# Spreading the next tile's transposes over a tile's products in a recommender tower, and moving the three dense layers among them

## The chip, the cores and the metric

One core of one Trainium2 chip runs the kernel. The metric is the device time of one execution in microseconds (us), as the median of several runs. The profile is of one more execution, with an own time and a span (first to last instruction).

## The reference

For a batch of 512 rows, 26 embedding rows of 128 numbers are looked up by the row's ids, one from each table. With the row's dense vector they make 27 vectors. The pair products are concatenated with the dense vector and go through three dense layers:

```
e  = stack([tbl_f[ids[:, f]] for f in range(26)])          # 512 x 26 x 128
sd = einsum('bfd,bd->bf', e, dense)                        # 26 products with the dense vector
ss = einsum('bfd,bgd->bfg', e, e)                          # 325 pairs of the upper triangle are kept
z  = concatenate([dense, sd, pairs(ss)])
h  = concatenate([z, dense])                               # 607 columns
h  = maximum(h @ W_top1 + b_top1, 0)                       # 512
h  = maximum(h @ W_top2 + b_top2, 0)                       # 256
y  = h @ W_top3                                            # 1
```

## The kernel before

The batch is cut into NT = 4 tiles of 128 rows. Everything is float32, and each written matmul of that type shows as two in the profile (a transpose as one).

A first stage, which the change doesn't touch, selects the rows of eight tables by matmuls with one-hot matrices, for all four tiles at once, while GpSimd (POOL) gathers the rows of the other eighteen tables by indirect DMAs, 18 for each tile, in the order of the tiles, into `vecs` (L300). The transposes of tile 0 are done in that stage.

Then come the four tiles. The steps of a tile t, on TensorE (PE) and on the two engines that empty its PSUM banks (VectorE, DVE, for e = 0 and ScalarE, ACT, for e = 1):

- `transposes(t, groups)`: the gathered vectors, in six groups of 4, 4, 4, 4, 2 and 1, are transposed into `tp` (PE L509, 19 transposes in a tile). Group g uses bank g % 2, so a bank's next group waits for the copy of its last one (`tp_copied`), and for its gathers (`gathered`). DVE copies the even groups, ACT the odd ones, to `vecsT` and `denseT` (L314, L317, L321).
- `products(t)`: 64 matmuls that make the pair products of two rows each, into the four banks of `gram` (PE L520, 128 in the profile). It waits for all transposes' copies of its tile, and for `gram_copied` of the tile before, since the tiles share `gram`.
- the Z copies (`products` of the copying engines, L333): 16 copies on DVE and 16 on ACT bring `gram` into `Z`, of which there are two (the second lies in `Wdb`).
- `layer1(t)`: 4 matmuls of the dense part (L533, 8 in the profile), 16 of the pairs with `Wz` (L539, 32 in the profile), which wait for the Z copies. Then a relu on both engines into `h1` (L361 on DVE, L429 on ACT).
- `layer2(t)` (L550, 16 in the profile) with a relu into `h2`, `layer3(t)` (L557, 4 in the profile), and a copy of the result to `y` (L400). The output goes out by one DMA at the end.

Each engine carries out its steps strictly in the order in which they are written. PE's is:

```
products(0)  transposes(1, all)  products(1)  layer1(0)
transposes(2, [0, 1])  layer2(0)  transposes(2, [2, 3])  layer3(0)  transposes(2, [4, 5])
products(2)  layer1(1)  transposes(3, [0, 1])  layer2(1)  layer3(1)  layer1(2)
transposes(3, [2, 3, 4, 5])  products(3)  layer2(2)  layer1(3)  layer3(2)  layer2(3)  layer3(3)
```

On DVE and ACT the Z copies of tile 0 are written ahead of the copies of the transposes of tile 1.

Of the kernel before, what the change touches and what calls it, by code (L numbers as in the profile page):

```python
# [11 lines left out]
P = 128  # L12
# [3 lines left out]
def dlrm_tower_kernel(nc, dense, ids, tables, W1, b1, W2, b2, W3, out):  # L16
# [3 lines left out]
    NT = B // P  # L20
    N1 = W1.shape[1]
    N2 = W2.shape[1]
    N1T, N2T = N1 // P, N2 // P
    ZC = 4
# [13 lines left out]
    NM = P // GS  # L38
# [26 lines left out]
    NG = len(GROUPS)  # L65
# [20 lines left out]
    with ExitStack() as ctx:  # L86
# [109 lines left out]
        SETUP_GROUPS = [[], [], [0, 1], [2], [3], [4], [5]] + [[]] * (NPK - 7)  # L196

        def wz_parts():  # L200

# [102 lines left out]
        def copy_out(e, eng, copy, relu):  # L304

            def transposes(t, groups):
                for g in groups:
                    if g % 2 != e:
                        continue  # L310
                    eng.wait_ge(tp_full[e], GPE * t + g // 2 + 1)
                    bank = tp[:, e, :]
                    if g == 0:
                        copy(denseT[:, t, :].rearrange("d (j m) -> d j m", j=GS),  # L314
                             bank[:, 0:P].rearrange("d (m j) -> d j m", j=GS))
                    for n, v0, nv in runs(GROUPS[g]):
                        last = copy(vecsT[:, t, :, v0:v0 + nv],  # L317
                                    bank[:, n * P:(n + nv) * P].rearrange("d (v b) -> d b v", v=nv))
                        lo, hi = max(v0, DUP), min(v0 + nv, DUP + ND)
                        if lo < hi:  # L320
                            last = copy(vecsT[:, t, :, NV + lo - DUP:NV + hi - DUP],  # L321
                                        bank[:, (n + lo - v0) * P:(n + hi - v0) * P].rearrange(
                                            "d (v b) -> d b v", v=hi - lo))
                    last.then_inc(tp_copied[e], 1)

            def products(t):
                eng.wait_ge(gram_full, t + 1)

                def fill(j, k, n_rows, c0):

                    src = gram[QUAD * j:QUAD * j + n_rows, :, :].rearrange("r a (q x) -> r x (a q)", x=PITCH)
                    c = j % SM * NV + c0
                    return copy(Z[t % 2][QUAD * k:QUAD * k + n_rows, :, NM * j:NM * (j + 1)], src[:, c:c + ZC, :])  # L333

                for j in (2 * e, 2 * e + 1):
                    for k in range(4):
                        last = fill(j, k, QUAD, QUADS[k][2])
                    last.then_inc(lower_filled[e], 1)
                for j in (2 * e, 2 * e + 1):

                    eng.wait_ge(lower_filled[e], 2 * t + j - 2 * e + 1)
                    for k in range(4):
                        last = fill(j, k, *QUADS[k][:2])
                last.then_inc(gram_copied[e], 1)

            def layer1(t):
                eng.wait_ge(l1_full[e], t + 1)
                for n in (2 * e, 2 * e + 1):
                    last = relu(h1[:, n, :], mlp[:, e, (n % 2) * P:(n % 2 + 1) * P], cols[:, n:n + 1])
                last.then_inc(h1_ready[e], 1)  # L350

            def layer2(t):
                eng.wait_ge(l2_full[e], t + 1)
                relu(h2[:, e, :], l2_acc[t][e], cols[:, N1T + e:N1T + e + 1]).then_inc(h2_ready[e], 1)

            return transposes, products, layer1, layer2

        @block.vector
        def _(dve):
# [67 lines left out]
        def _(act):  # L427
# [47 lines left out]
            transposes(0, SETUP_GROUPS[NPK - 1])  # L475
            act.wait_ge(cols_ready, 1)

            products(0)
# [10 lines left out]
            layer2(1)  # L489
            layer1(2)  # L490
            transposes(3, [2, 3, 4, 5])
            products(3)
            layer2(2)
            layer1(3)
# [3 lines left out]
        def _(pe):  # L498
# [13 lines left out]
            def products(t):  # L512
                for e in range(2):
                    pe.wait_ge(tp_copied[e], GPE * (t + 1))
                    if t:
                        pe.wait_ge(gram_copied[e], t)
                for m in range(NM):
# [6 lines left out]
                last.then_inc(gram_full, 1)  # L524

            def layer1(t):
                seen = min(t, NT - 2)
                if seen:

                    pe.wait_ge(y_copied, seen)  # L530
                    pe.wait_ge(h2_ready[1], seen)
                for n in range(N1T):
                    nc.tensor.matmul(mlp[:, n // 2, (n % 2) * P:(n % 2 + 1) * P], Wda[:, n * P:(n + 1) * P],  # L533
                                     denseT[:, t, :], start=(n % 2 == 0), stop=False, skip_group_check=True)
                for e in range(2):
                    pe.wait_ge(gram_copied[e], t + 1)
                for n in range(N1T):
                    for g in range(ZC):
                        last = nc.tensor.matmul(mlp[:, n // 2, (n % 2) * P:(n % 2 + 1) * P],  # L539
                                                Wz[:, g, n * P:(n + 1) * P], Z[t % 2][:, g, :], start=False,  # L540
                                                stop=(g == ZC - 1), skip_group_check=True)
                    if n % 2:
                        last.then_inc(l1_full[n // 2], 1)

            def layer2(t):
                for e in range(N2T):
                    for n in range(N1T):
                        if e == 0 and n % 2 == 0:
                            pe.wait_ge(h1_ready[n // 2], t + 1)
                        last = nc.tensor.matmul(l2_acc[t][e], W2s[:, n, e * P:(e + 1) * P], h1[:, n, :],  # L550
                                                start=(n == 0), stop=(n == N1T - 1))
# [67 lines left out]
            pe.wait_ge(placed, NPK)  # L619
            pe.wait_ge(pad_zeroed, 1)  # L620

            products(0)
            transposes(1, range(NG))
# [4 lines left out]
            transposes(2, [0, 1])  # L628
            layer2(0)
            transposes(2, [2, 3])  # L630
            layer3(0)
            transposes(2, [4, 5])
            products(2)
            layer1(1)
            transposes(3, [0, 1])
            layer2(1)
            layer3(1)
            layer1(2)
            transposes(3, [2, 3, 4, 5])
# [29 lines left out]
```

## Time and profile before

| what | value |
|---|---|
| median of 3 runs | 129.96 us (129.26 to 130.37) |
| profiled execution, own time | 128.68 us |
| its span | 126.9 us |
| mean granted TensorE clock | 0.946 of 2.4 GHz |
| busy in the span: PE / DVE / ACT / POOL | 84% / 63% / 52% / 55% |

The profiled execution's own time is 1.78 us over its span, and 1.28 us under the median of the runs. A busy share is a mean over both stages; a clock of 1.00 is 2.4 GHz, one of 0.50 is 1.2 GHz.

### The profile page before, as it was taken

What the parts mean: (1) busy time and instruction counts of PE and PEld (TensorE: products, weight loads), DVE (VectorE), ACT (ScalarE), POOL (GpSimd) and SP (SyncE); (2) the same over time, 40 slices, a digit from 0 to 9 for tenths busy, and PEclk for the clock granted to TensorE, in tenths of its full rate; (3) what the DMA queues carried; (4) which work ended last, traced back from release to release, by engine and by line L of the source; (5) the groups of instructions that cost most, each with busy time, mean ns of one, the idle gap of its engine ahead of it and who ended that gap; (6) DMA issues with size and microseconds to landing.
All of it is one profiled execution on the core that took longest, in us unless ns stands there. A gap on an engine that the chain in (4) does not pass through costs nothing.

```text
span 126.9 us, 2597 instructions
## 1 busy us (share of the span) xinstructions
PE 107.1 (84%) x998; PEld 85.5 (67%) x998; DVE 79.9 (63%) x188; ACT 66.3 (52%) x151; POOL 69.2 (55%) x82
## 2 busy tenths in 40 slices
PE   0679999999999999969309799997999896994993
PEld 0256766686557676649206799986999594984981
DVE  6596999996999999910893007962299114086121
ACT  7194959699729696430872107752295105085011
POOL 4877777787878787777778787878710000000000
PEclk9999999999999999999985559999999999999599
DMA  3999999995365221212112221212110000000000
GB/s 66 291 249 237 236 276 224 234 216 129 118 185 138 63 68 41 62 48 61 53 50 57 52 62 47 62 41 67 41 47 0 0 0 3 5 0 0 5 0 1
DMA packets 5079, 11.21 MB, mean 88 GB/s; under 512 B 1805, under 2 KB 2325, under 8 KB 5018
## 3 DMA queue, kind: packets, MB, share of 16 engines
q1 hardware_dynamic: 2762, 6.32, 19.9%
q0 software_dynamic: 2304, 4.72, 15.0%
q8 instruction: 8, 0.13, 0.4%
q14 instruction: 5, 0.04, 0.1%
HBM read 11.03 MB, written 0.00 MB: 87 GB/s over the span
## 4 chain that ended last, share of the span: by engine, by line
PE 54%; DVE 30%; issue 8%; DMA 3%; ACT 2%; SPq 1%; ACTq 0%
DVE onehot L383 14%; PE mlp L539 13%; PE gram L520 11%; PE mlp L600 7%; PE tp L509 6%; PE mlp L550 5%; DVE vecsT L317 4%; DVE Wdb L333 4%; DVE Z L333 4%; DMA table<-in_tbl_dram 3%; PE mlp L609 3%; DVE tab_lo L387 3%; PE mlp L533 3%; PE gram L584 2%; PE gram L573 2%
## 5 line engine op out<-in xcount | busy, mean ns | idle before, releaser
L300 POOL DMA_INDIRECT vecs<-in_tbl_dram,ids_all x72 | 68.1, 946 | 22.8 <-issue 21.7
L383 DVE TENSOR_SCALAR onehot<-gram,row_no 125x512 fp32r<-125x512 f32 x49 | 32.9, 741 | 2.9 <-PE gram L573 2.9
L600 PE MATMUL mlp<-onehot,tab_hi 125*128 125x512 f32 x66 | 20.3, 433 | 0.9 <-DVE onehot L383 0.6
L520 PE MATMUL gram<-vecsT 128*64 128x54 f32 x512 | 18.2, 240 | 3.2 <-ACT vecsT L317 2.1
L520 PEld LDWEIGHTS gram<-vecsT 128*64 128x64 f32 x512 | 17.8, 155 | 4.2 <-DVE vecsT L317 2.6
L600 PEld LDWEIGHTS mlp<-onehot,tab_hi 125*128 125x128 f32 x66 | 12.9, 204 | 7.3 <-DVE onehot L383 4.7
L609 PE MATMUL mlp<-onehot,tab_lo 125*128 125x512 f32 x66 | 17.1, 402 | 0.0
L509 PE MATMUL tp<-ident,vecs 128*128 128x128 f32 x72 | 11.8, 299 | 5.9 <-DVE vecsT L321 5.2
L333 DVE COPY Wdb<-gram 32x128 f32<-32x128 f32 (+3 forms) x32 | 9.0, 283 | 11.8 <-PE gram L520 11.3
L333 DVE COPY Z<-gram 32x128 f32<-32x128 f32 (+3 forms) x32 | 9.0, 283 | 11.0 <-issue 6.2
L453 ACT ACTIVATE onehot<-gram,row_neg 125x512 fp32r<-125x512 f32 x17 | 10.7, 686 | 9.7 <-PE gram L576 9.7
L609 PEld LDWEIGHTS mlp<-onehot,tab_lo 125*128 125x128 f32 x66 | 11.8, 188 | 4.4 <-DVE tab_lo L387 1.8
L509 PEld LDWEIGHTS tp<-ident,vecs 128*128 128x128 f32 x72 | 9.1, 152 | 8.1 <-DVE vecsT L321 5.4
L333 ACT COPY Wdb<-gram 32x128 f32<-32x128 f32 (+3 forms) x32 | 8.3, 258 | 11.3 <-PE gram L520 10.9
L333 ACT COPY Z<-gram 32x128 f32<-32x128 f32 (+3 forms) x32 | 8.3, 258 | 8.8 <-PE gram L520 4.2
L317 DVE COPY vecsT<-tp 128x256 f32<-128x256 f32 (+1 forms) x24 | 9.1, 429 | 5.2 <-PE tp L509 5.1
L429 ACT ACTIVATE h<-mlp,cols 128x128 f32<-128x128 f32 x11 | 3.6, 365 | 15.9 <-PE mlp L539 11.9
L387 DVE TENSOR_TENSOR tab_lo<-table,gram 125x512 fp32r<-125x512 f32 (+1 forms) x17 | 10.6, 662 | 1.1 <-PE gram L584 1.1
L539 PE MATMUL mlp<-Wdb,Wz 128*128 128x128 f32 x64 | 9.2, 313 | 2.0 <-DVE Wdb L333 2.0
L539 PEld LDWEIGHTS mlp<-Wdb,Wz 128*128 128x128 f32 x64 | 8.9, 227 | 2.2 <-DVE Wdb L333 2.2
L317 ACT COPY vecsT<-tp 128x128 f32<-128x128 f32 (+2 forms) x16 | 7.5, 518 | 5.5 <-PE tp L509 5.5
L463 ACT COPY vecsT<-mlp 128x512 f32<-128x512 f32 x8 | 8.7, 1086 | 3.1 <-PE mlp L609 3.1
(51 smaller groups left out, 102.1 us busy)
## 6 DMA issues: line engine op xcount, KB each, us to landing
table<-in_tbl_dram SPq DMA_DIRECT2D x7, 448.0 KB
vecs<-in_tbl_dram,ids_all POOLq DMA_INDIRECT x72, 2.5
table<-in_tbl_dram SPq DMA_DIRECT2D x1, 560.0 KB
W2s<-in_W_top_dram SPq DMA_DIRECT2D x1, 512.0 KB
Wz<-in_W_top_dram SPq DMA_DIRECT2D x25, 16.0 KB
table<-in_tbl_dram SPq DMA_DIRECT2D x7, 52.0 KB
dense_sb<-in_r_dense_features_dram SPq DMA_DIRECT2D x1, 256.0 KB, 4.5
Wda<-in_W_top_dram SPq DMA_DIRECT2D x1, 256.0 KB, 11.6
```

The lines of the kernel that those rows point to most:

```text
L300: nc.gpsimd.indirect_dma_start(vecs[:, t % SLOTS, AT[v], :], None, tables[v - 1], bass.IndirectOffsetOnAxis(ids_all[:, t, v - 1:v], 0)).th ...
L317: last = copy(vecsT[:, t, :, v0:v0 + nv], bank[:, n * P:(n + nv) * P].rearrange("d (v b) -> d b v", v=nv))
L333: return copy(Z[t % 2][QUAD * k:QUAD * k + n_rows, :, NM * j:NM * (j + 1)], src[:, c:c + ZC, :])
L383: nc.vector.tensor_scalar(onehot[:, u % 2, r, :], wanted_dve, row_no[RS[u]][0:KP, r:r + 1], None, ALU.is_equal).then_inc(onehot_dve, 1)
L387: nc.vector.tensor_tensor(tab_lo[:, u % 2, r:r1], table[:, u % TB, r:r1], passed[(chunks(u) + n) % 2][:, 0:r1 - r], ALU.subtract).then_inc ...
L453: nc.scalar.activation(onehot[:, u % 2, r, :], wanted_act, ACT.Abs, bias=row_neg[RS[u]][0:KP, r:r + 1]).then_inc(apart_ready, 1)
L463: nc.scalar.copy(vecsT[:, :, :, picks[u]], mlp[:, u % 2, :].rearrange("d (t b) -> d t b", b=P)).then_inc(placed, 1)
L509: last = nc.tensor.transpose(tp[:, e, n * P:(n + 1) * P], src, ident[:])
L520: last = nc.tensor.matmul(gram[CT * i:CT * (i + 1), m // MB, o:o + GC], vecsT[:, t, b:b + SM, :].rearrange("d b v -> d (b v)"), vecsT[:, t ...
L539: last = nc.tensor.matmul(mlp[:, n // 2, (n % 2) * P:(n % 2 + 1) * P], Wz[:, g, n * P:(n + 1) * P], Z[t % 2][:, g, :], start=False, stop=( ...
L600: nc.tensor.matmul(mlp[:, u % 2, :], tab_hi[:, u % 2, r, :], onehot[:, u % 2, r, :], start=(r == 0), stop=False)
L609: last = nc.tensor.matmul(mlp[:, u % 2, :], tab_lo[:, u % 2, r, :], onehot[:, u % 2, r, :], start=False, stop=(r == RS[u] - 1))
```

## The change

On PE the steps are cut finer and put in another order:

- The transposes of a tile t + 1 no longer follow `products(t)`: for t = 0 and 1 they stand in three portions, ahead of `products(t)` and amid it, which is cut at 12 and 24 of its 32 steps (`M1`, `M2`). Those of tile 3 are spread over the steps from `products(2)` to the second layer-1 part of tile 2. The copying engines take the copies of the transposes ahead of the Z copies accordingly.
- Layer 1 is cut into `layer1_dense` and `layer1_pairs`. The dense part of tile 0 and two groups of transposes stand between `products(0)` and `products(1)`, the pairs of tile 0 between `products(1)` and `products(2)`, while tile 1's Z copies run. The dense part of tile 3 goes to `tp` instead of `mlp`.
- `layer2(0)` and `layer3(0)` stand amid `products(2)`.
- `idle(bank, n)` is new: n matmuls (2n in the profile) whose result nobody reads, 12 ahead of `products(1)` and 8 ahead of the pairs of tile 3.

The diff, first of PE, then the new function, DVE's order and the accumulators:

```diff
-            products(0)
-            transposes(1, range(NG))
-            products(1)
+            transposes(1, [0, 1])
+            products(0, 0, M1)
+            transposes(1, [2, 3])
+            products(0, M1, M2)
+            transposes(1, [4, 5])
+            products(0, M2, NM)
+            layer1_dense(0)
+            transposes(2, [0, 1])
+            idle(mlp[:, 1, :], 12)
+            products(1, 0, M1)
+            transposes(2, [2, 3])
+            products(1, M1, M2)
+            transposes(2, [4, 5])
+            products(1, M2, NM)
             pe.wait_ge(wz_loaded, 16 * len(wz_parts()))
             pe.wait_ge(w2_loaded, 16)
-            layer1(0)
-            transposes(2, [0, 1])
+            layer1_pairs(0, range(N1T))
+            transposes(3, [0])
+            products(2, 0, M1)
             layer2(0)
-            transposes(2, [2, 3])
+            products(2, M1, M2)
             layer3(0)
-            transposes(2, [4, 5])
-            products(2)
-            layer1(1)
-            transposes(3, [0, 1])
+            products(2, M2, NM)
+            layer1_dense(1)
+            layer1_pairs(1, range(N1T))
+            transposes(3, [1, 2])
             layer2(1)
+            transposes(3, [3])
             layer3(1)
-            layer1(2)
-            transposes(3, [2, 3, 4, 5])
-            products(3)
+            layer1_dense(2)
+            layer1_pairs(2, [0, 1])
+            transposes(3, [4, 5])
+            layer1_pairs(2, [2, 3])
+            products(3, 0, NM)
+            layer1_dense(3)
             layer2(2)
-            layer1(3)
+            idle(tp[:, 1, :], 8)
+            layer1_pairs(3, range(N1T))
             layer3(2)
             layer2(3)
             layer3(3)
...
+            def idle(bank, n):
+                for _ in range(n):
+                    nc.tensor.matmul(bank[:, 3 * P:4 * P], ident[:], ident[:], start=False, stop=True,
+                                     skip_group_check=True)
...
+            transposes(1, range(NG))
             products(0)
-            transposes(1, range(NG))
+            transposes(2, range(NG))
             products(1)
             layer1(0)
-            transposes(2, [0, 1])
+            transposes(3, [0])
             layer2(0)
-            transposes(2, [2, 3])
             layer3(0)
-            transposes(2, [4, 5])
             products(2)
             layer1(1)
-            transposes(3, [0, 1])
+            transposes(3, [2])
             layer2(1)
             layer3(1)
+            transposes(3, [4])
             layer1(2)
-            transposes(3, [2, 3, 4, 5])
             products(3)
...
-        l2_acc = [[tp[:, e, 0:P] if t == NT - 2 else mlp[:, e, 2 * P:3 * P] for e in range(2)] for t in range(NT)]
-        l3_acc = [tp[0:1, 0, P:2 * P] if t == NT - 2 else mlp[0:1, 0, 3 * P:4 * P] for t in range(NT)]
+        l1_acc = [[(tp if t == NT - 1 else mlp)[:, n // 2, n % 2 * P:(n % 2 + 1) * P] for n in range(N1T)]
+                  for t in range(NT)]
+        l2_acc = [mlp[:, e, 2 * P:3 * P] for e in range(2)]
+        l3_acc = [gram[0:1, 0, 0:P] if t == NT - 2 else mlp[0:1, 0, 3 * P:4 * P] for t in range(NT)]
```

ACT's order is changed in the same way: its copies of tile 1's transposes ahead of `products(0)`, of tile 2's ahead of `products(1)`, and those of tile 3 in two portions, [1] after `layer1(1)` and [3, 5] after `layer2(1)`.

## Rows read from the trace of the kernel before

**Rows 1.** The page: PE's busy line, and its granted clock in 40 slices

```profile
PE 107.1 (84%) x998; PEld 85.5 (67%) x998; DVE 79.9 (63%) x188; ACT 66.3 (52%) x151; POOL 69.2 (55%) x82
...
PEclk9999999999999999999985559999999999999599
```

**Rows 2.** The chain that ended last: start us, us, what; from 54 us on

```profile
54.25 6.19 issue
...
65.23 0.29 DVE denseT L314
...
66.35 0.22 DVE vecsT L321
...
70.51 6.34 PE gram L520 x128
76.85 1.09 PE mlp L533 x8
77.94 3.57 PE mlp L539 x32
81.51 0.87 PE tp L509 x8
82.38 2.02 PE mlp L550 x16
...
85.83 0.57 PE tp L509 x3
...
87.09 3.94 PE gram L520 x128
...
92.12 3.57 PE mlp L539 x32
...
99.87 1.16 PE mlp L533 x8
...
107.28 3.96 PE gram L520 x128
...
116.09 5.47 PE mlp L539 x32
121.55 0.53 PE tp L557 x4
```

**Rows 3.** Stretches: engines' busy time, then granted clock, DMA share, GB/s

```profile
61.40:65.50 4.10, 0.02 (x1) 0.00 (x0) 3.87 (x15) 3.91 (x15) 2.97 (x4) 1.00 0.17 48
65.50:66.00 0.50, 0.00 (x0) 0.00 (x0) 0.50 (x3) 0.30 (x2) 0.50 (x1) 0.59 0.43 115
...
75.50:76.00 0.50, 0.50 (x18) 0.50 (x16) 0.00 (x0) 0.00 (x0) 0.50 (x1) 0.67 0.51 131
104.40:107.20 2.80, 1.63 (x13) 1.17 (x12) 1.33 (x4) 1.73 (x5) 0.00 (x0) 1.00 0.00 0
...
114.10:116.00 1.90, 0.00 (x1) 0.00 (x0) 1.82 (x7) 1.81 (x7) 0.00 (x0) 1.00 0.00 0
116.50:117.00 0.50, 0.50 (x6) 0.50 (x5) 0.00 (x0) 0.00 (x0) 0.00 (x0) 0.80 0.00 0
120.00:120.50 0.50, 0.50 (x6) 0.50 (x6) 0.00 (x0) 0.00 (x0) 0.00 (x0) 0.79 0.00 0
```

**Rows 4.** Timeline, all engines: start us, us, instructions, idle before

```profile
56.45 3.94 PE L520 MATMUL gram<-vecsT 128*64 128x54 f32 x128 [1.15 <-issue]
...
60.44 4.76 DVE L333 COPY Z<-gram 32x128 f32<-32x128 f32 x16 [6.19 <-issue]
...
66.61 3.24 PE L509 MATMUL tp<-ident,vecs 128*128 128x128 f32 x11 [5.19 <-DVE vecsT L321]
...
69.11 0.94 POOL L300 DMA_INDIRECT vecs<-in_tbl_dram,ids_all  x1 [0.30 <-issue]
...
91.59 0.94 POOL L300 DMA_INDIRECT vecs<-in_tbl_dram,ids_all  x1 [0.30 <-issue]
...
91.96 3.74 PE L539 MATMUL mlp<-Wdb,Wz 128*128 128x128 f32 x32
...
100.86 3.74 PE L539 MATMUL mlp<-Z,Wz 128*128 128x128 f32 x32
...
123.99 0.91 PE L557 MATMUL mlp<-h,cols 128*1 128x128 f32 x4
```

**Rows 5.** The gathers' line L300 as a whole

```profile
L300 POOL DMA_INDIRECT vecs<-in_tbl_dram,ids_all x72: 940/944/1097, 2.8 to 91.6; - x72
...
DMA to landing us min/median/max: 2.4/2.5/8.8
```

More of the change, by code:

```diff
@@ L196, in dlrm_tower_kernel @@
         SETUP_GROUPS = [[], [], [0, 1], [2], [3], [4], [5]] + [[]] * (NPK - 7)
+        M1, M2 = 3 * NM // 8, 3 * NM // 4
         def wz_parts():
@@ L348, in layer1 @@
                 for n in (2 * e, 2 * e + 1):
-                    last = relu(h1[:, n, :], mlp[:, e, (n % 2) * P:(n % 2 + 1) * P], cols[:, n:n + 1])
+                    last = relu(h1[:, n, :], l1_acc[t][n], cols[:, n:n + 1])
                 last.then_inc(h1_ready[e], 1)
@@ L353, in layer2 @@
                 eng.wait_ge(l2_full[e], t + 1)
-                relu(h2[:, e, :], l2_acc[t][e], cols[:, N1T + e:N1T + e + 1]).then_inc(h2_ready[e], 1)
+                relu(h2[:, e, :], l2_acc[e], cols[:, N1T + e:N1T + e + 1]).then_inc(h2_ready[e], 1)
             return transposes, products, layer1, layer2
@@ L476, in _ @@
             act.wait_ge(cols_ready, 1)
+            transposes(1, range(NG))
             products(0)
-            transposes(1, range(NG))
+            transposes(2, range(NG))
             products(1)
             layer1(0)
-            transposes(2, [0, 1])
             layer2(0)
-            transposes(2, [2, 3])
-            transposes(2, [4, 5])
             products(2)
             layer1(1)
-            transposes(3, [0, 1])
+            transposes(3, [1])
             layer2(1)
+            transposes(3, [3, 5])
             layer1(2)
-            transposes(3, [2, 3, 4, 5])
             products(3)
@@ L510, in transposes, with products @@
                     last.then_inc(tp_full[e], 1)
[L512 to L517, printed above, removed]
+            def products(t, m0, m1):
+                if m0 == 0:
+                    for e in range(2):
+                        pe.wait_ge(tp_copied[e], GPE * (t + 1))
+                        if t:
+                            pe.wait_ge(gram_copied[e], t)
+                for m in range(m0, m1):
                     for i in range(GS // SM):
@@ L523, in products, with layer1_dense, layer1_pairs @@
                             vecsT[:, t, b:b + SM, 0:NV], start=True, stop=True)
[L524 to L531, printed above, removed]
+                if m1 == NM:
+                    last.then_inc(gram_full, 1)
+            def layer1_dense(t):
+                if t and t < NT - 1:
+                    pe.wait_ge(y_copied, t)
+                    pe.wait_ge(h2_ready[1], t)
                 for n in range(N1T):
-                    nc.tensor.matmul(mlp[:, n // 2, (n % 2) * P:(n % 2 + 1) * P], Wda[:, n * P:(n + 1) * P],
-                                     denseT[:, t, :], start=(n % 2 == 0), stop=False, skip_group_check=True)
+                    nc.tensor.matmul(l1_acc[t][n], Wda[:, n * P:(n + 1) * P], denseT[:, t, :],
+                                     start=(n % 2 == 0), stop=False, skip_group_check=True)
+            def layer1_pairs(t, ns):
                 for e in range(2):
                     pe.wait_ge(gram_copied[e], t + 1)
-                for n in range(N1T):
+                for n in ns:
                     for g in range(ZC):
-                        last = nc.tensor.matmul(mlp[:, n // 2, (n % 2) * P:(n % 2 + 1) * P],
-                                                Wz[:, g, n * P:(n + 1) * P], Z[t % 2][:, g, :], start=False,
-                                                stop=(g == ZC - 1), skip_group_check=True)
+                        last = nc.tensor.matmul(l1_acc[t][n], Wz[:, g, n * P:(n + 1) * P], Z[t % 2][:, g, :],
+                                                start=False, stop=(g == ZC - 1), skip_group_check=True)
                     if n % 2:
@@ L549, in layer2 @@
                             pe.wait_ge(h1_ready[n // 2], t + 1)
-                        last = nc.tensor.matmul(l2_acc[t][e], W2s[:, n, e * P:(e + 1) * P], h1[:, n, :],
+                        last = nc.tensor.matmul(l2_acc[e], W2s[:, n, e * P:(e + 1) * P], h1[:, n, :],
                                                 start=(n == 0), stop=(n == N1T - 1))
```

6 lines of the change are left out of this document (removed).

## The prediction

> **What bounds the kernel now.** I read the busy shares and the clock by slices first. PE is busy for 84% of the span, more than any other engine, and its clock stands at full except in two dips [rows 1]. So after the table stage I look for two things: stretches in which PE has nothing to do, and PE work done at the low clock. The chain of waits shows both [rows 2]. From 54.25 us it has a piece without an owner, in which ACT places the last selected rows and products(0) runs; products(0) starts at 56.45 [rows 4]. Then DVE makes the Z copies of tile 0 and after them the copies of the transposes, up to 66.57, and the chain comes back to PE. Two steps meet there. Z copies take 4.76 us on DVE, and the copies of tile 1's transposes stand behind them on both engines, so PE, which has issued two groups, can't go on until 66.61: the row's idle time is 5.19 us [rows 4]. The reader should see that this wait isn't PE's work being late but an order on the copying engines.
>
> The stretches show what it costs besides [rows 3]. From 61.40 to 65.50 PE does nothing, the clock falls inside the next half microsecond (0.59 on the mean of it), and comes back inside 75.50 to 76.00. In between lie the transposes of tile 1 and three quarters of products(1), which takes 6.34 us where products(2) takes 3.94 [rows 2]. The second dip has the same shape: nothing on PE from 114.10 to 116.00, since only the Z copies of tile 3 are left, a fall within 116.50 to 117.00 and a return within 120.00 to 120.50. The pairs of tile 3 take 5.47 us where those of tile 0 take 3.57 [rows 2, 3].
>
> Between the dips PE is nearly full. The gaps left are of tp banks waiting for copies. The transposes and their gaps cost 0.87 for eight, and 85.83 to 87.09, so 1.26, for the last three and the copy behind them [rows 2].
>
> **The change part by part.** I follow PE through the new order, with prices by the chain's rows at full clock [rows 2]: eight transposes 0.87 (four 0.44, three 0.33), one of the 32 product steps 3.94/32 = 0.123, the dense part 1.09, of which the pipeline's start is 0.1 to 0.2 where work stands ahead of it (I take 0.9 to 1.0), pairs 3.57, a layer 2 of 16 2.02, of which some 0.2 was a wait (1.8). An idle matmul isn't in the trace; it has the shape of a pairs matmul, whose two records cost 3.57/16 = 0.223, so twelve are 2.7 us and eight 1.8.
>
> First stage, 56.4 to the start of products(1). The transposes of tile 1 (19, so 2.07) are now ahead of and amid products(0) (3.94). The DVE copy of group 0 takes 65.23 to 66.57 = 1.34 [rows 2], less than the 12 product steps (1.48) that stand between it and the next use of its bank; groups 2 and 4 are shorter. So nobody waits, and products(0) ends at 56.4 + 2.07 + 3.94 = 62.4 (60.4 before). The Z copies of tile 0 run from there to 67.2 on DVE. PE meanwhile does the dense part (0.9), eight transposes of tile 2 (0.87) and the idle matmuls (2.7), 4.5 us in all, and ends at 66.9, ahead of the copies. Their whole price is hidden by the 4.76 us of DVE; without that cover they would be 2.7 us. products(1) starts at about 67.5 (a start after several waits was 0.2 us behind the last copy in the rows), against 70.51: 3.0 us gained, though the products begin later, since the tp copies are no longer behind the Z copies.
>
> Second stage, to the start of the pairs of tile 0. products(1) at full clock with its eleven transposes is 3.94 + 1.2 = 5.15, so it ends at 72.65. Before, the pairs started at 77.94: gained 5.3 in all, 2.4 of the new part being the clock. One wait is near. The copies of tile 2's group 0 stand behind the Z copies (67.2 + 1.34 = 68.6), 12 product steps end at 67.5 + 1.48 = 69.0, so it fits by 0.4. The last gather of tile 2, the 54th, is issued at 69.11; with 2.5 us to landing [rows 4, 5] it is there at 71.6, when PE asks for it at about 71.5. If the landing counts from the end of its issue it is 72.6 and costs up to 1.0. I take 0.1.
>
> Third stage, to the end of the pairs of tile 1. The pairs of tile 0 (3.57) and four transposes (0.44) run beside the Z copies of tile 1 (72.65 to 77.5), which have taken away nothing from PE before: pairs beside copies and pairs beside almost none both take 3.74 [rows 4]. PE is done at 76.7 and waits 1.0 us for `gram`, until 77.7. Then products(2) 3.94 with layer 2 and 3 of tile 0 amid (1.8 and 0.5), the dense part and the pairs of tile 1 (0.95 and 3.57): 88.4. Before they ended at 92.12 + 3.57 = 95.69 [rows 2]: gained 7.3. What was gained here is `layer2`, `layer3` and transposes that no longer stand between copies.
>
> Fourth stage, to products(3). The Z copies of tile 2 start after products(2), at 84.0, and end at 88.8, and the relu of layer 1 stands behind them on DVE (about 0.6), so layer2(1) starts at 89.5 with eight transposes in the gap. Layer 2 1.8, four transposes 0.44, layer 3 and the copy of y 0.9, dense 1.0, pairs 3.57 and three transposes 0.33: 97.5. The last gather, issued at 91.59 [rows 4], lands at 94.1 to 95.0, and PE asks for it at 95.6. products(3) started at 107.28: gained 9.8.
>
> Last stage. products(3) 3.96 ends at 101.45, the Z copies at 106.25. PE fills them with dense (0.95), layer 2 (1.8) and eight idle matmuls (1.8), 4.55 in all, so again under the 4.8. The pairs of tile 3 at full clock: 3.57 instead of 5.47, to 109.9. Before, they ended at 121.55, and 5.35 us followed to the end of the span; that is unchanged (layer 3 of tile 2 only goes to `gram`). Sum: 109.9 + 5.35 = 115.3.
>
> The sum has nothing for cutting the products. There are some 14 more changes between kinds of matmul on PE, and the trace shows a first matmul 0.1 us after its load at a change, often hidden by the work before. Zero is the lower bound, 1.5 the upper, and I take 0.5, nearer to the hidden case. Products beside vecsT copies aren't in the trace either; the nearest rows (pairs beside Z copies, unchanged) say zero, and a tenth on three products would be 1.2 as upper bound. Below nothing neither can be, as the order of the work gives no other saving. So the span is 115.8 us (126.9 - 11.1), its own time 117.6 with the same 1.78 around it, and with the 1.28 us that the median lay above the profiled execution, **118.9 us**.
>
> **A rule against this change.** From 104.40 to 107.20 PE had only transposes, tails and gaps, 1.63 us busy of 2.80, and the clock stayed at 1.00 [rows 3]. The Trainium skill, page TensorE: Matmul & The Clock Gate, section Part 4: PE-mode transpose, says that the transpose mode does not count as busy for the gate, so work spread out with transposes would look idler than it is. By the row nothing falls and the sum stays at 118.9; by the rule taken to its end the time would be that of rival 4. The row speaks against the rule deciding here: by my sum the longest stretch of transposes and pause in the new order is 76.3 to 77.7, half as long as the row's.
>
> **The rivals.** (1) As summed, 118.9, between 117.1 (no cost for the cuts, less offset to the median) and 120.5 (the late landing, half of the costs of cutting).
>
> (2) The clock falls all the same, because idle matmuls or the mix with transposes don't keep it. For it: the fall after 114.10 came though PE had been full up to there, and only 1.9 us empty. Against it: the 2.8 us of rows 3 held. Its price is a fall like either of before: the second one cost 5.47 - 3.57 = 1.9, giving 120.8; the first, ten us long (65.6 to 75.7) with PE full, cost 2.4 on products(1) alone and, with the pairs in it, up to 5: 124. Half of that is likeliest, 121 to 123.
>
> (3) The cuts and copies cost more than I take: 1.5 for changes of kind, 1.2 for slowed products, 1.0 for the landing, all together 3.2 above my values: 122.1.
>
 The pairs' rows give the price, 1.9 us more on 3.57 with part of it at full clock [rows 2]; so at least half a microsecond for each one of PE's work. The new stage has about 44 us of PE work, so 22 or more, 141 us; it turns into a loss once more than some 21 us of work are at the low clock (11.1 divided by 0.53). Against it: products(2) at 3.94 directly behind transposes and a pause [rows 2].
>
> (5) The change doesn't do what it says: PE still waits for tp copies, as a copying engine gets to them late. The order on DVE and ACT puts them ahead of the Z copies, so only the 0.4 us of margin in the second stage is at stake, and the result stays within case 1.
>
> **How the numbers follow.** Case 1 (with 5) has 0.74, case 2 0.15, case 3 0.07, case 4 0.03, and 0.01 is left for anything unseen that ends within 1%. The likeliest gives 118.9. The range goes from 117.0, and must take in the costs' bounds and most of case 2: up to 122.5. A change of under 1% (1.3 us) is what runs of this kernel can't tell from none. Faster by over 1%: 0.95; within 1%: 0.02; slower by over 1%: 0.03.
>
> **What would show it.** In the new profile: a granted clock at full from 56 us to the end; no PE gap above 1.1 us behind 56 us; products(1) starting at 67 to 68, products(3) at 97 to 99; the idle matmuls ending before the Z copies of their stage. The largest gap should be the one before products(2), for `gram`. Wrong would be: a dip of the clock, products that take clearly over 3.94 us when their transposes are taken off, or a wait for a gather ahead of the last transposes of tile 2 above 1 us.

## The result, and the profile after

The changed kernel takes 119.12 us (median of 4 runs, 118.60 to 120.14), against 129.61 us of the kernel before (4 runs, 128.44 to 130.37). The medians have a ratio of 0.919; the ratio with its 95% interval, here and below, is 0.923 (0.913 to 0.933), since it is taken from the fast runs of each kernel alone. The forecast was 118.9. Its profiled execution took 119.15 us with a span of 117.3 us and a mean granted clock of 1.00.

The page first. PE's busy time is what it was, 107.1 us, in a shorter span, although 40 records of idle matmuls have come to it, since no real work is done at 1.2 GHz in the tile stage. The clock's row has no dip [rows 1]:

```profile
PE 107.1 (91%) x1038; PEld 85.6 (73%) x1038; DVE 80.1 (68%) x188; ACT 66.3 (57%) x151; POOL 69.2 (59%) x82
...
PEclk9999999999999999999999999999999999999999
```

The chain of waits of the changed kernel from the end of the table stage on (start us, us, what) answers to [rows 2]. `products` is line 524, the pairs are 545, the transposes 512, and the selecting matmuls of the table stage 620:

```profile
53.42 1.84 PE mlp L620 x8
55.26 1.15 issue
56.41 1.06 PE tp L512 x8
57.48 1.54 PE gram L524 x48
59.02 1.02 PE tp L512 x8
60.04 1.54 PE gram L524 x48
61.58 0.48 PE tp L512 x3
62.06 1.10 PE gram L524 x32
...
68.05 1.61 PE gram L524 x48
69.66 1.02 PE tp L512 x8
...
78.69 1.61 PE gram L524 x48
...
90.09 0.87 PE tp L512 x8
...
99.46 3.90 PE gram L524 x128
...
108.19 3.84 PE tp L545 x32
```

The reader should see three things. The chain runs over PE up to 63.16, over DVE's Z copies to 68.05, over PE again, and so on: where DVE has the chain, PE's next step needs its Z copies, ahead of products(1) and (2) to free `gram`, ahead of the last pairs as their operand. The last pairs take 3.84 instead of 5.47 us. And the pieces between products are dearer than alike pieces elsewhere: eight transposes take 1.02 amid products and 0.87 between the pairs and layer 2.

The idle matmuls (line 569) end before the copies that they cover, at 67.77 of 67.96 and at 107.99 of 108.15. PE's timeline, with the idle time before an instruction:

```profile
64.93 2.84 PE L569 MATMUL mlp<-ident 128*128 128x128 f32 x24
68.05 1.61 PE L524 MATMUL gram<-vecsT 128*64 128x54 f32 x48 [0.27 <-DVE Z L339]
...
78.69 1.61 PE L524 MATMUL gram<-vecsT 128*64 128x54 f32 x48 [0.71 <-DVE Wdb L339]
...
94.40 1.16 PE L537 MATMUL mlp<-denseT,Wda 128*128 128x128 f32 x8 [0.45 <-DVE y L406]
...
106.04 1.95 PE L569 MATMUL tp<-ident 128*128 128x128 f32 x16
108.19 3.84 PE L545 MATMUL tp<-Wdb,Wz 128*128 128x128 f32 x32 [0.20 <-DVE Wdb L339]
```

A measure used below is the **tile stage**: the span's end less the end of the last table matmul. Before that matmul all kernels do the same, except where said, and its end moves from 54.6 to 58.3 us between profiles, which is more than most edits are worth. It is read from one profile of each kernel. Before, the last table matmul ends 1.15 ahead of 56.45 [rows 4], so the tile stage is 126.9 - 55.3 = 71.6 us. After the change it is 117.3 - 55.26 = 62.0. So 9.6 us went out of the tile stage.

### The profile page after: what moved, and what is told of

It reads as the page before. It is cut to its first block, busy times and chain, and to the rows that moved or that the text cites. A ratio compares the mean times of both kernels' runs of the same rounds, so it can differ in the third digit from the quotient of the medians.

```text
span 117.3 us, 2678 instructions
## 1 busy us (share of the span) xinstructions
PE 107.1 (91%) x1038; PEld 85.6 (73%) x1038; DVE 80.1 (68%) x188; ACT 66.3 (57%) x151; POOL 69.2 (59%) x82
## 4 chain that ended last, share of the span: by engine, by line
PE 57%; DVE 32%; issue 4%; DMA 3%; ACT 1%; SPq 1%; ACTq 0%
DVE onehot L389 16%; PE gram L524 14%; PE mlp L611 9%; DVE Wdb L339 8%; PE mlp L545 6%; PE tp L512 6%; PE mlp L555 5%; PE mlp L620 5%; DVE Z L339 4%; PE tp L545 3%; DMA table<-in_tbl_dram 3%; PE gram L595 2%; DVE tab_lo L393 2%; PE mlp L537 2%; PE gram L584 2%
## 5 line engine op out<-in xcount | busy, mean ns | idle before, releaser
L611 PE MATMUL mlp<-onehot,tab_hi 125*128 125x512 f32 x66 | 20.8, 440 | 1.0 <-DVE onehot L389 1.0
L524 PE MATMUL gram<-vecsT 128*64 128x54 f32 x512 | 17.0, 223 | 1.0 <-DVE Wdb L339 0.7
L524 PEld LDWEIGHTS gram<-vecsT 128*64 128x64 f32 x512 | 15.8, 138 | 2.7 <-issue 2.4
L512 PE MATMUL tp<-ident,vecs 128*128 128x128 f32 x72 | 10.5, 276 | 0.0
L450 ACT CAST tab_hi<-table 125x1024 fp32r<-125x1024 f32 (+1 forms) x8 | 8.6, 1073 | 3.4 <-DMA table<-in_tbl_dram 3.1
L462 ACT ACTIVATE onehot<-onehot 125x512 fp32r<-125x512 f32 x17 | 9.7, 630 | 0.0
L512 PEld LDWEIGHTS tp<-ident,vecs 128*128 128x128 f32 x72 | 8.2, 141 | 0.8
```

What stands on the lines that cost most here:

```text
L462: nc.scalar.activation(onehot[:, u % 2, r, :], onehot[:, u % 2, r, :].bitcast(F32), ACT.Relu, bias=1.0, scale=-1.0).then_inc(onehot_act, 1)
L524: last = nc.tensor.matmul(gram[CT * i:CT * (i + 1), m // MB, o:o + GC], vecsT[:, t, b:b + SM, :].rearrange("d b v -> d (b v)"), vecsT[:, t ...
L611: nc.tensor.matmul(mlp[:, u % 2, :], tab_hi[:, u % 2, r, :], onehot[:, u % 2, r, :], start=(r == 0), stop=False)
```

## The experiments

Unless said otherwise, each edit is made to the changed kernel, and medians are of 4 to 6 runs. The kernels ran in four batches, each on one chip: the two kernels themselves; then `no_idle` to `early_tr_l3`; then `late5` to `cut3`; then the last three. The kernel before ran in each, with medians of 129.61, 128.69, 128.76 and 128.50 us. The changed kernel ran only in the first and the last, with medians of 119.12 and 120.33, so a variant of the two batches between can't be set against it by its median to better than about a microsecond.

Four of the thirty runs of the kernel before in the last three batches took 125.76 to 126.26 us, at a mean clock of 0.972 or 0.973 in place of 0.946. None of them has a profile, so which dip was missing or shorter is open; but the low clock isn't the same in every run of that kernel.

**Without the idle matmuls** (`no_idle`):

```diff
-            idle(mlp[:, 1, :], 12)
...
-            idle(tp[:, 1, :], 8)
```

> The changed kernel without both groups of idle matmuls. Theory (the clock needs them): PE is then empty from 64.9 to 68.0 us and from 106.0 to 108.2, the clock falls at least at one place, as it did in the kernel before after 1.9 us with nothing on PE, and the time rises by 1.9 us for the last place and by 2.4 to 5 for the first: 121 to 126 us. Rival (the new order alone keeps the clock, idle matmuls are decoration): 119.1 us, unchanged, clock 1.00 throughout.

Measured: 122.28 us (121.21 to 122.46), tile stage 120.7 - 55.4 = 65.3. All four runs had a granted clock of 0.971 to 0.986. PE's timeline has the two gaps, and three stretches of its profile (engines' busy time, then the clock, DMA share, GB/s) show the falls behind them, as before [rows 3]:

```profile
68.20 2.02 PE L524 MATMUL gram<-vecsT 128*64 128x54 f32 x48 [2.95 <-DVE Z L339]
...
109.87 5.47 PE L545 MATMUL tp<-Wdb,Wz 128*128 128x128 f32 x32 [1.99 <-DVE Wdb L339]
```

```profile
69.00:70.00 1.00, 1.00 (x28) 1.00 (x23) 0.49 (x2) 0.00 (x0) 0.70 (x2) 0.59 0.32 78
...
108.00:109.80 1.80, 0.00 (x0) 0.00 (x0) 1.72 (x7) 1.70 (x7) 0.00 (x0) 1.00 0.00 0
110.00:111.00 1.00, 1.00 (x6) 1.00 (x7) 0.20 (x1) 0.00 (x0) 0.00 (x0) 0.57 0.06 16
```

After 2.95 us with nothing on PE (65.25 to 68.20) and 1.99 us (107.88 to 109.87), the clock fell while PE was already at work again. The theory holds, at the lower end of its range: the tile stage is 3.3 us longer, 1.5 of it from the start of products(1) to the pairs of tile 0 (68.20 to 75.38, against 68.05 to 73.70) and 1.6 on the last pairs. The two groups weren't taken out singly.

**The idle matmuls alone, in the order of before** (`before_idle`):

```diff
             products(0)
-            transposes(1, range(NG))
+            transposes(1, [0, 1])
+            idle(mlp[:, 1, :], 23)
+            transposes(1, [2, 3, 4, 5])
             products(1)
@@ layer1, between its dense part and its pairs
+                if t == NT - 1:
+                    idle(mlp[:, 1, :], 8)
```

> The kernel before with idle matmuls alone put in: 23 where PE waits behind the first two groups of tile 1's transposes, 8 ahead of the pairs of tile 3; the order of the work is unchanged. Theory: the clock stays at 1.00 and gives back 2.4 us on products(1), about 1 on the transposes ahead of it and 1.9 on the last pairs: 124.5 us, so about half of the gain of the change is the clock's and half the order's. Rival (nearly all of the gain is the clock's): 121 us or less. Rival (the dips hid behind other waits): above 127 us.

Measured: 123.46 us (123.13 to 123.58), clock 1.00 in all four runs, tile stage 121.8 - 55.2 = 66.6. It lies a microsecond under the first theory. PE's timeline:

```profile
66.53 1.09 PE L509 MATMUL tp<-ident,vecs 128*128 128x128 f32 x8
...
69.43 3.94 PE L520 MATMUL gram<-vecsT 128*64 128x54 f32 x128 [0.69 <-ACT vecsT L317]
...
83.61 3.94 PE L520 MATMUL gram<-vecsT 128*64 128x54 f32 x128 [0.69 <-ACT vecsT L317]
...
112.61 3.84 PE L541 MATMUL mlp<-Wdb,Wz 128*128 128x128 f32 x32 [0.20 <-DVE Wdb L333]
```

So thirty-one matmuls whose result nobody reads give 5.0 us of the 9.6. With these two kernels the gain divides: from before, idle matmuls give 5.0 and the order another 4.6; the order first gives 6.3 and the idle matmuls then 3.3. Where the order's part lies is read from the two timelines at full clock, here and of the changed kernel: products(1) starts at 69.43 and 68.05 us, products(2) at 83.61 and 78.69, products(3) at 103.81 and 99.39, the last pairs at 112.61 and 108.19. So it is made by the start of products(2), by the copies moved ahead and by the pairs of tile 0, which run beside the Z copies of tile 1 while layer 2 of tile 0 and most transposes no longer stand ahead of products(2). The order is worth more without idle matmuls, as it shortens the empty stretch (2.95 us in place of 5.19) and less of the span is at the low clock (a mean of 0.971 in place of 0.946).

**Transposes in place of the idle matmuls** (`idle_tr`). The transposes use a bank in which a layer-1 sum is open, so for tiles 0 and 3 the dense part of layer 1 is lost from part of the sums:

```diff
-            idle(mlp[:, 1, :], 12)
+            idle_transposes(mlp[:, 1, :], 24)
...
-            idle(tp[:, 1, :], 8)
+            idle_transposes(tp[:, 1, :], 16)
```

> The changed kernel with transposes of the identity in place of the idle matmuls, 24 and 16 of them, which take PE as long (0.11 us each). If transposes hold the clock as matmuls do: 119.1 us and a clock of 1.00. If they don't count (the rule of the page TensorE: Matmul & The Clock Gate in the Trainium skill): as without any idle matmuls, 121 to 126 us.

Measured: six runs, 118.82, 119.27, 119.27, 121.18, 121.33 and 122.18 us. Five of the six have a clock of 1.00, where none of the four without idle work had. So transposes hold the clock here as matmuls do. The one with a clock of 0.984 is the profiled one, and its timeline has another cause for the fall:

```profile
73.60 0.30 PE L512 MATMUL tp<-ident,vecs 128*128 128x128 f32 x1 [1.67 <-DMA vecs<-in_tbl_dram,ids_all]
73.83 1.30 PE L524 MATMUL gram<-vecsT 128*64 128x54 f32 x32
75.06 5.26 PE L545 MATMUL mlp<-Z,Wz 128*128 128x128 f32 x32
```

PE came to the last transpose of tile 2 at 71.9 and waited 1.67 us for its gather, the 54th, which had been issued at 69.63. The clock fell behind that, and the pairs took 5.26. What made the two longest runs, 121.33 and 122.18 us, long at a clock of 1.00 isn't in a profile.

**Two waits less** (`early_tr_l3`): the first two groups ahead of the wait for the last placed rows, and tile 1's layer-3 result in `gram`.

```diff
+            transposes(1, [0, 1])
             pe.wait_ge(wd_ready, 1)
             pe.wait_ge(placed, NPK)
             pe.wait_ge(pad_zeroed, 1)
-            transposes(1, [0, 1])
@@ accumulators, layer1_dense and ahead of products(3)
-        l3_acc = [gram[0:1, 0, 0:P] if t == NT - 2 else mlp[0:1, 0, 3 * P:4 * P] for t in range(NT)]
+        l3_acc = [gram[0:1, 0, 0:P] if t in (1, NT - 2) else mlp[0:1, 0, 3 * P:4 * P] for t in range(NT)]
-                    pe.wait_ge(y_copied, t)
+                    if t == 1:
+                        pe.wait_ge(y_copied, t)
+            pe.wait_ge(y_copied, 2)
```

> A version meant to beat both: the first two groups of tile 1's transposes go ahead of the wait for the last placed rows (PE is empty there for 1.15 us), and the layer-3 result of tile 1 goes to gram, so that the dense part of tile 2 needn't wait 0.45 us for the copy of y. Theory: PE's order is the path there, so 1.0 and 0.4 us less, 117.7 us. Rival: the copies of these transposes now meet the placing of the last rows on ACT and the sum of Wda on DVE and come late for the next groups; then 118.5 to 119.1 us.

Measured: 119.48 us (118.78 to 119.76), so no gain in the median; the tile stage of its profile is 117.0 - 55.6 = 61.4, a gain of 0.6 of the expected 1.4. Neither account of it was right. The copies came in time; what took the other 0.8 is mostly a wait, again for the 54th gather, issued at 69.40:

```profile
72.53 0.30 PE L512 MATMUL tp<-ident,vecs 128*128 128x128 f32 x1 [0.56 <-DMA vecs<-in_tbl_dram,ids_all]
```

**That transpose moved** (`late5`, and `early_late5` on top of `early_tr_l3`):

```diff
-            transposes(2, [4, 5])
+            transposes(2, [4])
             products(1, M2, NM)
...
             layer1_pairs(0, range(N1T))
+            transposes(2, [5])
@@ ACT
-            transposes(2, range(NG))
+            transposes(2, [1, 3])
             products(1)
+            transposes(2, [5])
```

> The changed kernel with one group moved: the sixth group of tile 2 (one transpose, whose rows come by the 54th gather) goes from amid products(1) to behind the pairs of tile 0, and its copy on ACT behind ACT's Z copies of tile 1. Theory (the 54th gather lands within some tenths of us of the time when PE asks, and a late landing stops PE): medians of 118.7 to 119.1 us and a narrower spread, no run above 119.6. Rival (gathers are no limit in the changed kernel): 119.1 us with the same spread. Rival (the copy behind ACT's Z copies is late for products(2)): 119.4 us or more.

Measured: 119.68 us (118.40 to 122.13, 6 runs). The spread is wider, not narrower, all at a clock of 1.00. The tile stage is 118.3 - 56.2 = 62.1, as without the edit, whose profile had no such wait. The expectation failed on the spread; `after_again` below shows a likely reason.

> The version early_tr_l3 with the same group moved. In early_tr_l3 the 1.0 us gained ahead was lost on a wait of 0.56 us for the 54th gather. Theory: without that wait PE's order is the path again: products(0) starts 0.6 earlier than in the changed kernel, the dense part of tile 2 0.45 earlier, the moved group saves a little more: 117.8 to 118.2 us. Rival (something else, such as the last gather of tile 3, takes its place): 118.8 us or more.

Measured: 118.77 us (117.24 to 119.67, 6 runs); tile stage 117.5 - 56.9 = 60.6, so 1.4 under the changed kernel: about 1.0 up to the start of products(0) and the 0.45 ahead of tile 2's dense part.

```profile
54.95 1.98 PE L621 MATMUL mlp<-onehot,tab_lo 125*128 125x512 f32 x8
...
58.10 1.61 PE L525 MATMUL gram<-vecsT 128*64 128x54 f32 x48 [0.30 <-issue]
```

The median lies between the theory's 118.2 and the rival's 118.8. The profiled execution took 119.30 us in spite of its shorter tile stage, as its table stage ended at 56.9.

**Layer 2 and 3 of tile 0 ahead of products(2)** (`l23_ahead`):

```diff
-            products(2, 0, M1)
             layer2(0)
-            products(2, M1, M2)
             layer3(0)
-            products(2, M2, NM)
+            products(2, 0, NM)
```

> The changed kernel with layer2(0) and layer3(0) in one piece ahead of products(2), which is no longer cut. Theory: layer2(0) then waits for the relus behind the Z copies of tile 1 and layer3(0) for one more relu, in all 1.3 us in which PE has nothing else, and 0.5 us of cutting cost are saved: 119.8 us. Rival (the cuts cost nothing): 120.3 us. Rival (the relus come in time, the place doesn't matter): 118.6 us.

Measured: 121.31 us (119.59 to 122.80, 4 runs), tile stage 121.0 - 58.3 = 62.7, 0.7 over the changed kernel. By the tile stage the first account is met to a tenth; PE waits 1.29 us for the relu instead of 0.71 for `gram`, and products(2) in one piece takes 3.87 by the chain. The median isn't explained by that: two of the four runs had a clock of 0.985 and 0.986, and the profiled one, at 1.00, is the longest, with a table stage up to 58.3. PE's timeline:

```profile
82.32 2.05 PE L555 MATMUL mlp<-h,W2s 128*128 128x128 f32 x16 [1.29 <-DVE h L367]
84.30 0.91 PE L562 MATMUL mlp<-h,cols 128*1 128x128 f32 x4
85.14 3.94 PE L524 MATMUL gram<-vecsT 128*64 128x54 f32 x128
```

**Two cuts more** (`cut3`):

```diff
-            products(3, 0, NM)
+            products(3, 0, M1)
+            for _ in range(8):
+                nc.tensor.transpose(tp[:, 1, 3 * P:4 * P], ident[:], ident[:])
+            products(3, M1, M2)
+            idle(tp[:, 1, :], 1)
+            products(3, M2, NM)
```

> The changed kernel with products(3), in one piece there (3.90 us), cut at 12 and 24 steps: eight transposes of the identity in the first cut, one idle matmul in the second. By the price of such work between its own kind, 0.87 and 0.22 us, it would be 3.90 + 1.09 = 4.99 us from the first to the last product. Theory (each change between products and another kind costs 0.1 to 0.15 us): 5.4 to 5.6 us, the eight transposes taking 1.02 as they do amid products(0). Rival (cuts are free, the 1.02 comes from the copies that run beside): 5.0 us, as no copy runs beside products(3).

Measured, by the chain of its one run (the time was 122.60 us):

```profile
101.18 1.54 PE gram L524 x48
102.72 1.02 PE tp L668 x8
103.75 1.54 PE gram L524 x48
105.29 0.42 PE tp L569 x2
105.70 1.10 PE gram L524 x32
```

From 101.18 to 106.80 is 5.62 us, 0.63 over the 4.99 of the same work in pieces of its own kind, for four changes of kind: 0.16 each. No copy of a transpose runs beside it. The rival is out, and the theory's range is passed by a little.

**The changed kernel again, and the clock at the start** (`after_again`, `warm_only`, `warm_early`). `warm(n)` is n idle matmuls into `tp`; `warm_early` is `early_late5` with them:

```diff
             pe.wait_ge(ident_ready, 1)
+            warm(3)
             pe.wait_ge(idsf_ready, 1)
...
+            warm(2)
             pe.wait_ge(idsT_ready, 2)
...
             spread(0)
+            warm(1)
```

> The changed kernel itself, on the same chip as the next two, since the runs of one kernel differ by more than these versions should. Theory (the difference between runs lies in the table stage, where the clock is low at the start and rises at 11 to 17 us, and not in the tile stage): the stage from the end of the table matmuls to the end of the span takes 62.0 us as in its first profile, while the whole time lies anywhere from 118 to 122 us. Rival (the tile stage varies as well, by waits for gathers): a tile stage over 62.5 us in its profile.

Measured: 120.33 us (118.85 to 121.49, 6 runs), tile stage 117.8 - 55.7 = 62.1. The profile is as the theory had it. But two of the six had a clock of 0.984 and 0.986, at 121.49 and 121.03, so in those the clock fell somewhere; the profile is of another run, and where it fell isn't recorded. So the table stage moves, and the clock's falls are likely to be a second source. How the table stage moves is read in the table matmuls. The line of eight selecting matmuls near 12 us (`mlp<-onehot,tab_lo`) has this row in the changed kernel's first profile:

```profile
12.06 2.10 PE L620 MATMUL mlp<-onehot,tab_lo 125*128 125x512 f32 x8
```

and this one in that of `l23_ahead`:

```profile
12.55 3.78 PE L620 MATMUL mlp<-onehot,tab_lo 125*128 125x512 f32 x8
```

It is the same work, in the second at little more than half the speed. The first, whose table stage ended at 55.3, had the full speed from about 12 us on, the second, which ended at 58.3, only from about 18. The other profiles bear it out: in twelve of the thirteen the table stage ends 40.9 to 41.2 us behind these eight matmuls, early or late, and in `l23_ahead`, still slow after them, 42.0.

> The changed kernel with six more idle matmuls at its very start: three before the row ids have landed, two while DVE copies them, one while ACT casts the first table. Theory (the clock is at 1.2 GHz at the start, and rises sooner if PE is kept busy from 1.7 us on): the first eight selecting matmuls or most of them take 0.25 instead of 0.43 us, the table stage ends at 53.5 to 54.5 us instead of 55.3 to 58.3, and the median is 1.5 to 3 us below that of the changed kernel beside it, with less spread. Rival (the table stage is bound by DVE's one-hots and hides it): within 0.5 us. Rival (the idle matmuls hold up the first steps): slower by up to 1 us.

Measured: 119.19 us (118.72 to 120.50, 6 runs), 1.1 under `after_again` in the same batch. That is less than the 1.5 to 3 of the first theory, and outside both rivals. In its profile the same eight matmuls start at 11.28 and the table stage ends at 54.5, where the first theory put it. But its tile stage is 63.5 instead of 62.0, as PE now waits 1.22 us for the 54th gather (issued at 69.55):

```profile
73.05 0.30 PE L512 MATMUL tp<-ident,vecs 128*128 128x128 f32 x1 [1.22 <-DMA vecs<-in_tbl_dram,ids_all]
```

> The same six idle matmuls at the start of early_late5. Theory: both gains add up, 1.4 us of the tile stage and what warm_only gives: 115.5 to 117 us. Rival (PE now comes to the last gathers, whose times don't move, too early: the gathers of tile 2 or 3 become the wait): about as warm_only.

Measured: 117.81 us (117.54 to 120.20, 6 runs), 2.5 under the 120.33 of the changed kernel beside it. By medians that is 0.917 of the kernel before, and 0.936 for `after_again`. The ratios with intervals are 0.9365 (0.925 to 0.948) and 0.945 (0.935 to 0.955); they are nearer to 1 because they are taken against the three runs of the kernel before at 125.8 to 126.2 us in this batch. The tile stage is 116.1 - 55.4 = 60.7, without a wait for a gather. It has the lowest median of all versions; the intervals of the two still overlap, and 117.8 is above the 115.5 to 117 expected. Its own profile shows a reason:

```profile
8.20 3.46 PE L619 MATMUL mlp<-onehot,tab_hi 125*128 125x512 f32 x8
```

These first eight selecting matmuls took 2.8 us in `warm_only`, so the clock still rose late here, and the table stage ended at 55.4, no sooner than the 55.3 of the changed kernel's first profile. Six idle matmuls at the start don't always do; what this profile gained is the tile stage's 1.3 us. Its two longest runs had clocks of 0.985 and 0.986.

## Why the prediction was right, and where it was not

The time (118.9 against 119.12) came out nearer than its steps did. Stage by stage, from the chain:

| point on PE | predicted | measured |
|---|---|---|
| products(0) ends | 62.4 | 63.16 |
| products(1) starts | 67.5 | 68.05 |
| pairs of tile 0 start | 72.65 | 73.80 |
| products(2) starts | 77.7 | 78.69 |
| pairs of tile 1 end | 88.4 | 90.09 |
| products(3) starts | 97.5 | 99.46 |
| pairs of tile 3 end | 109.9 | 112.03 |
| from there to the span's end | 5.35 | 5.27 |

**What bounds the kernel, and the order**: right. PE and DVE's Z copies take turns on the chain, the copies of transposes have left it, and the largest gap, 0.71 us, is the one before products(2) that the sum had at 1.0. Of the two starts named as signs, products(1) at 67 to 68 was met, by a hair, and products(3) at 97 to 99 was not, at 99.46.

**The clock**: right in that the idle matmuls keep it up, shown by taking them out and by putting them alone into the old order. It held in eight of the ten runs of the changed kernel, not in all. Their separate worth, 3.3 to 5.0 us, was not forecast as a term. The 5.0 divide by the rows of `before_idle` into 2.4 on products(1) (3.94 for 6.34), 1.6 on the last pairs (3.84 for 5.47) and 1.0 on the transposes ahead of products(1), which took 66.61 to 70.51 before and 66.53 to 69.43 there. The prediction had the first, left out the last, and put 1.9 for the pairs, since it set 5.47 against pairs that start right behind other work (3.57); behind a wait they take 3.84.

**The cuts of the products**: the term that was mis-sized. The prediction took 0.5 for them, nearer to its lower bound, and 1.5 as the upper. By the table the stages with cuts lost 0.76 up to the end of products(0), 0.60 in products(1) and 0.70 from products(2) to the end of tile 1's pairs, 2.1 in all. Not all of it is cuts. The dense part was put at 0.95, but took 1.09 as in the prediction's own rows [rows 2], and the first eight transposes, which PE starts from empty, took 1.06 instead of 0.87. Twelve changes of kind at the 0.16 of `cut3` are 1.9; by the pieces themselves it is about 1.6: each of the three products took 4.18 to 4.25 in its pieces against 3.94 in one, each group of transposes amid them 0.15 more than beside its own kind, and layer 2 1.98 amid products against 1.79 directly behind a dense part. So the cuts cost 1.6 to 1.9 us, above the upper bound, and one of the prediction's signs of being wrong, products clearly over 3.94 with their transposes taken off, came true. The rival that put it on copies running beside falls with `cut3`. The span is 1.5 us over the predicted 115.8, most of it for this.

**The median's distance from the profile**: also wrong. 1.28 us were added because the median of before lay so far above the profiled run; in the changed kernel the two agree (119.12 and 119.15). In the changed kernel and its variants such a distance comes from where the table stage happened to end; for the kernel before, with one profile, that is likely and not shown. The two errors, 1.5 too little and 1.3 too much, cancel, and that the forecast came within 0.3 us is luck.

**The gather**: taken at 0.1 us, with 1.0 as its bound. In the changed kernel's profile there is no wait: the 54th, issued at 69.17, landed 2.5 us later, at 71.7, and PE was ready for its transpose at 72.6. In three variants the wait was 0.56, 1.22 and 1.67 us. PE was there 0.6 to 0.8 us earlier, but that alone doesn't make them: the transfer was issued 0.2 to 0.5 us later, and could be used only 3.1, 3.5 and 4.0 us after that. With 2.5 us to landing the waits would have been 0.2 us at most. So the bound of 1.0 was too low for such a landing, though in none of the changed kernel's own profiles did it matter. What makes a gather land late is open.

**The rule on transposes.** The Trainium skill, page TensorE: Matmul & The Clock Gate, Part 4: PE-mode transpose, says that transpose mode doesn't count as PE-busy in the same way. Forty transposes in place of the idle matmuls left the clock at 1.00 in five of six runs, where without either it fell in all four. So for keeping the clock up the trace disagrees with the page, and the measurement decides here. Whether transposes alone would raise it from the low level no run shows. Rival 4, with the clock low for most of the tile stage, has fallen.

Still open: what makes the clock fall in some runs of the changed kernel (two of ten, at 121.03 and 121.49 us) and in two each of `l23_ahead`'s and `warm_early`'s. In the profile of `idle_tr` it fell behind a wait for a late gather; no profile of these three caught a fall.

## What to carry to other kernels

Where two engines take turns because they share a buffer, put small urgent copies ahead of the long batch, and as much of the waiting engine's other work as there is beside the batch: here that was half of the gain. Where PE has to wait some microseconds for others, cheap matmuls in the gap are worth trying by themselves first, as they gave 5.0 of 9.6 us with a dozen changed lines. When PE's path shortens by about a microsecond, look next at the streams that don't shorten, here the gathers: they turned two small gains into waits, until the one transpose that needed them was moved. In `warm_early`, which has that move, the two gathers issued at 68.12 and 69.37 took 4.3 us to land, and PE waited for neither.

## What the runs showed of the hardware that was not expected

- A change between 54-column products and another kind of matmul on PE costs 0.16 us, with no copy running beside (`cut3`: 0.63 us for four changes, in one profile).
- A fall of the clock may come after PE is at work again: in `no_idle` it came behind 2.95 us and behind 1.99 us of nothing. The mean clock of 0.59 from 69 to 70 and of 0.57 from 110 to 111 put the falls at about 69.2 and 110.1 us, so 1.0 and 0.3 us into the new work. In `idle_tr` one came behind only 1.67 us with nothing on PE, about a microsecond after PE had started again.
- The granted clock may be silent on the start. It is printed as 1.00 for the first slices, yet eight matmuls of 512 columns took 2.10 us at 12.06 in one execution and 3.78 at 12.55 in another. Go by the durations there. By the ends of the table stage in the profiles (54.6 to 58.3 us), that start moves the time of this kernel by more than most of the edits above.
- A gather was usable 3.1 us (72.53 - 69.40), 3.5 us (73.05 - 69.55) and 4.0 us (73.60 - 69.63) after the start of its issue, where the view of the gathers gives a median landing of 2.5 us for the kernel before [rows 5]. In the changed kernel that view's median is 3.5, since it mixes the two stages: 8.0 for those from 3 to 20 us, 2.5 from 60 us on. Late landings come in groups: in `idle_tr` the six around this one had a median of 3.8, where the changed kernel's had 2.5.
